# Graph layer and expert network on one core: the Clifford product behind the degree product, and a node table stored in partition order

## What was changed

The degree products come first in TensorE's queue and the Clifford product behind them. On DVE the gate of the relations moves from before the one-hots to between their first and second pair of halves, and the fills of two small rows move to the front. On ACT the sums of x's first two chunks stand ahead of the steps that wait for the gate. Node n's row of the table is now (n mod 128) * 49 + n div 128, so that the seven rows that a partition stores of a chunk lie one behind the other; one more DVE operation turns the source indices into rows, and the gathers wait for it.

```diff
 # SyncE
-hv = htab.rearrange("(t p) c -> p t c", p=P)
+hv = htab.rearrange("(p t) c -> p t c", t=NT)
 for c in range(XC):
     sp.wait_ge(hs_dve, c + 1)
     sp.wait_ge(hs_act, c + 1)
     sp.dma_start(hv[:, c * XN:(c + 1) * XN, :], xall[:, c * XN:(c + 1) * XN, :]).then_inc(tab_h, 16)
 ...
 # GpSimd, ahead of the first gathers of nodes
 pool.wait_ge(w2_mm, 1)
-pool.wait_ge(ld_src, 16)
+pool.wait_ge(src_rows, 1)
 ...
 # ScalarE
+early = min(2, XS // XN)
 ...
+sums_of(0)
 act.wait_ge(gsum, 1)
 s_.activation(egate[0:RT, :], gate[0:RT, :], ACT.Exp, scale=-1.0).then_inc(gexp, 1)
-sums_of(0)
+for c in range(1, early):
+    sums_of(c)
 act.wait_ge(gated, 1)
 ...
-for c in range(1, XS // XN):
+for c in range(early, XS // XN):
     sums_of(c)
 ...
 # TensorE
-pe.wait_ge(cl_ready, 1 + 2 * len(NEG))
-for m in range(3):
-    for k in range(2):
-        last = pe.matmul(AGG[0:M3, m, 0:D], km[:, k, m * M3:(m + 1) * M3], UT[:, k, :],
-                         start=k == 0, stop=k == 1)
-last.then_inc(w2_mm, 1)
 pe.wait_ge(oh_done, 1)
 with pe.Fori(0, HIT) as i:
     ...
+pe.wait_ge(cl_ready, 1 + 2 * len(NEG))
+for m in range(3):
+    for k in range(2):
+        last = pe.matmul(AGG[0:M3, m, 0:D], km[:, k, m * M3:(m + 1) * M3], UT[:, k, :],
+                         start=k == 0, stop=k == 1)
+last.then_inc(w2_mm, 1)
 ...
 # VectorE
+for g in range(NG):
+    if END[g] > BEGIN[g]:
+        v.memset(orow[:, BEGIN[g]:END[g]], float(origin[g]))
+        v.memset(lrow[:, BEGIN[g]:END[g]], float(span[g] - W))
 dve.wait_ge(ld_src, 16)
 v.tensor_scalar(lo_i, src[:, :], P - 1, None, ALU.bitwise_and)
 link(v.tensor_scalar(hi_i, src[:, :], 7, None, ALU.logical_shift_right))
 v.tensor_copy(lo_b, lo_i)
+v.scalar_tensor_tensor(out=src[:, :], in0=lo_i, scalar=NT, in1=hi_i, op0=ALU.mult, op1=ALU.add).then_inc(src_rows, 1)
 v.tensor_copy(hi_b, hi_i).then_inc(bins, 1)
-dve.wait_ge(ld_rel, 48)
-link(v.tensor_tensor(rprod[0:RT, :, :], rel[0:RT, :, :], gwb[0:RT, 0:D].unsqueeze(1).to_broadcast([RT, 4, D]), ALU.mult))
-link(v.reduce_sum(gate[0:RT, :], rprod[0:RT, :, :], AX.X))
-v.tensor_scalar(gate[0:RT, :], gate[0:RT, :], gbc[0:RT, :], None, ALU.add).then_inc(gsum, 1)
 ...
-onehots(0, first)
+onehots(0, first // 2)
+dve.wait_ge(ld_rel, 48)
+link(v.tensor_tensor(rprod[0:RT, :, :], rel[0:RT, :, :], gwb[0:RT, 0:D].unsqueeze(1).to_broadcast([RT, 4, D]), ALU.mult))
+link(v.reduce_sum(gate[0:RT, :], rprod[0:RT, :, :], AX.X))
+v.tensor_scalar(gate[0:RT, :], gate[0:RT, :], gbc[0:RT, :], None, ALU.add).then_inc(gsum, 1)
+onehots(first // 2, first)
 dve.wait_ge(gexp, 1)
 ...
-for g in range(NG):
-    if END[g] > BEGIN[g]:
-        v.memset(orow[:, BEGIN[g]:END[g]], float(origin[g]))
-        v.memset(lrow[:, BEGIN[g]:END[g]], float(span[g] - W))
```

More of the change, by code:

```diff
@@ L232, in build @@
         oh_far = sem("type_distances")
+        src_rows = sem("src_to_table_rows")
         x_stats = sem("x_stats")
```

## The computation

```python
# x (6250, 256); src, dst, edge_type (100000,), dst sorted; relation_emb (500, 256)
def gnn(h, src, dst, edge_type):                  # h = layernorm(x)
    m = clifford_linear(h[src] * r[edge_type], msg_w, msg_b)
    gate = sigmoid(r[edge_type] @ gate_w.T + gate_b)
    norm = maximum(deg_src[src] * deg_dst[dst], 1.0) ** -0.5
    h_agg = segment_sum(m * gate * norm, dst)
    return clifford_linear(h + h_agg, upd_w, upd_b)

def ffn(x):                                       # x = layernorm(x), 8 experts
    w = softmax(x @ Wr + br)
    y = (relu(bn2(relu(bn1(x @ W1 + b1)) @ W2 + b2)) @ Wo + bo)
    return (y * w).sum(over experts)

x = x + gnn(layernorm(x), src, dst, edge_type)
x = x + ffn(layernorm(x))
```

## The kernel as it stood

| | |
|---|---|
| time, median of 3 runs | 1969.09 us (1968.08 to 1969.21) |
| profiled execution, its own time | 1968.35 us |
| span of its profile | 1966.5 us |
| busy: PE, PE weight loads | 1867.5 us (95%), 1689.2 us (86%) |
| busy: POOL, ACT, DVE | 1405.1 us (71%), 1005.1 us (51%), 787.6 us (40%) |
| 27 to 111 us: PE busy, granted clock | 76.84 of 84 us, 0.53 |
| 240 to 300 us: PE busy, granted clock | 48.10 of 60 us, 0.89 |
| 400 to 1600 us: PE busy, granted clock | 1200 of 1200 us, 1.00 |

### One profiled run, no edit

One profiled execution on the slowest core, in us unless ns is written; L12 is line 12 of the kernel. 1 busy time (PEld: TensorE's weight loads), 2 busy tenths in 40 slices (PEclk: granted clock), 3 DMA queues, 4 the chain that ended last, 5 costly groups with the idle time before them and its releaser, 6 DMA issues.

```text
span 1966.5 us, 35243 instructions
## 1 busy us (share of the span) xinstructions
PE 1867.5 (95%) x13045; PEld 1689.2 (86%) x13046; DVE 787.6 (40%) x1833; ACT 1005.1 (51%) x2286; POOL 1405.1 (71%) x1410
## 2 busy tenths in 40 slices
PE   5837978999999999999999999999999999999998
PEld 4827977989989989988998998998998998998888
DVE  6964333343333433334334333343343333343342
ACT  3734644555545545545555455555555554553445
POOL 3867777777777777777777777777777777777600
PEclk8557989999999999999999999999999999999999
DMA  8166434434434434434434434444443443443400
GB/s 242 52 223 213 125 106 121 125 103 125 124 104 125 126 102 124 124 103 127 123 104 125 124 107 121 126 113 115 125 124 102 127 124 103 126 111 106 105 12 6
DMA packets 97137, 232.32 MB, mean 118 GB/s; under 512 B 24748, under 2 KB 45482, under 8 KB 97055
## 3 DMA queue, kind: packets, MB, share of 16 engines
q0 software_dynamic: 66336, 184.06, 35.1%
q1 hardware_dynamic: 29904, 46.21, 7.5%
q10 hardware_dynamic: 815, 1.16, 0.2%
HBM read 217.90 MB, written 13.44 MB: 118 GB/s over the span
## 4 chain that ended last, share of the span: by engine, by line
PE 86%; POOL 6%; issue 3%; DVE 3%; DMA 0%; ACT 0%; SPq 0%; DVEq 0%; POOLq 0%
PE z L750 33%; PE y L780 17%; PE agg L795 16%; PE pr L804 9%; POOL H L404 4%; PE y L726 3%; PE y L717 2%; POOL R L404 2%; PE y L678 2%; DVE H L933 2%; PE z L702 1%; PE y L738 1%; PE y L718 1%; PE y L772 1%; DVE big L973 0%
## 5 line engine op out<-in xcount | busy, mean ns | idle before, releaser
L404 POOL DMA_INDIRECT H<-h_table,src x784 | 768.3, 980 | 246.8 <-issue 244.7
L404 POOL DMA_INDIRECT R<-r_table,typ x598 | 624.4, 1044 | 201.3 <-issue 199.8
L588 ACT ACTIVATE h<-z,bns 128x256 f32<-128x256 f32 (+1 forms) x864 | 416.6, 539 | 622.1 <-PE z L750 619.5
L1137 DVE SCALAR_TENSOR_TENSOR acc<-y,wg,acc 128x256 f32<-128x256 f32 x392 | 173.5, 480 | 679.8 <-PE y L780 679.5
L795 PE MATMUL agg<-S,H 128*86 128x64 f32 x4704 | 396.3, 242 | 0.7 <-issue 0.7
L795 PEld LDWEIGHTS agg<-S,H 128*86 128x86 f32 x4704 | 392.3, 159 | 1.9 <-issue 1.2
L750 PE MATMUL z<-hT,big 128*128 128x256 f32 (+1 forms) x1728 | 384.8, 366 | 1.9 <-ACT h L588 1.9
L780 PE MATMUL y<-big,h 128*128 128x256 f32 x1568 | 378.2, 382 | 1.7 <-DVE lg L1100 1.6
L750 PE MATMUL z<-h,big 128*128 128x256 f32 (+1 forms) x1728 | 375.9, 360 | 0.4
L750 PEld LDWEIGHTS z<-h,big 128*128 128x128 f32 x1728 | 305.3, 191 | 36.8 <-ACT h L588 1.0
L780 PEld LDWEIGHTS y<-big,h 128*128 128x128 f32 x1568 | 291.3, 190 | 42.1 <-issue 1.9
(11 more groups left out here) (161 smaller groups left out, 1070.3 us busy)
## 6 DMA issues: line engine op xcount, KB each, us to landing
H<-h_table,src POOLq DMA_INDIRECT x784, 2.8
tb<-in_typ_row SPq DMA_DIRECT2D x24, 448.0 KB
R<-r_table,typ POOLq DMA_INDIRECT x598, 2.8
h_table<-big SPq DMA_DIRECT2D x7, 910.0 KB
big<-in_x SPq DMA_DIRECT2D x7, 896.0 KB, 10.9
big<-in_w SPq DMA_DIRECT2D x8, 768.0 KB, 4.5
acc<-in_x SPq DMA_DIRECT2D x22, 256.0 KB, 5.4
out<-acc SPq DMA_DIRECT2D x22, 256.0 KB
```

Of the source, the lines that this page charges most:

```text
L404: pool.indirect_dma_start(out=to[:, b * DX:(b + 1) * DX], out_offset=None, in_=tab, in_offset=bass.IndirectOffsetOnAxis(ap=ix[:, J * SB + ...
L588: last = s_.activation(o[:, m, 0:wide_], z_[:, m, 0:wide_], ACT.Relu, bias=bns[:, l, 1, c:c + 1], scale=bns[:, l, 0, c:c + 1])
L1137: last = v.scalar_tensor_tensor(out=acc[:, g % 3, t, :], in0=b[:, t * D:(t + 1) * D], scalar=wg[:, t, e_:e_ + 1], in1=acc[:, g % 3, t, :], ...
```

## Forecast, written ahead of the run

The prediction took the startup chain to the first node gather, then gathers and TensorE, to set the pace; 11.3 us from the degrees plus 4 us from the stores made 15.3 us, giving 1954 us, range 1948 to 1961 us.

## Timing with the edit

New time over old: 0.9926, so faster.

| | before | after |
|---|---|---|
| time, median | 1968.59 us (1967.8 to 1969.21, 4 runs) | 1953.77 us (1952.06 to 1956.37, 4 runs) |
| ratio of the times | | 0.9926, 95% interval 0.9909 to 0.9943 |
| profiled execution, its own time; span | 1968.35; 1966.5 us | 1955.06; 1953.0 us |
| DVE reads the finished degrees at | 110.37 us | 99.64 us |
| first store of the node table issued at | 113.54 us | 102.82 us |

One execution, of the kernel with the gate put back in front, took 3147.53 us at a granted clock of 0.57 and is left out; all other times here are of fast runs.

The account below looks back on a forecast made before the run.

Parts of the forecast that it names:

- The late start of the degrees on TensorE: Degree loop: VectorE's 8.84 us idle with both buffers full, TensorE sitting behind the Clifford product, would go.
- The wait for the gate's weights: VectorE ahead of the one-hots: its 3.43 us idle for the gate's weights would go, the gate running between one-hots.
- the added operation to cost 0.95: VectorE ahead of the one-hots: one new operation over 128 x 784 would take about 0.95 us.
- The degrees, 11.3 us forecast: End of the degree loop: 3.43 + 8.84 - 0.95 = 11.3 us earlier.
- The stores were given 4 us: Node-table stores, 27 us before: longer runs would save half of GpSimd's 8.26 us wait, 4 us.
- the long runs might spread worse over the DMA engines: Node-table stores: half as long again, 13.5 us more, giving 1971 us; chance of slower overall 0.03.
- GpSimd's gathers of relation rows shift along with the degrees: GpSimd before the node gathers: relation gathers move with the degrees, so stores can save up to the 8.26 us wait.
- the lower end of the range: Whole kernel: 1948 us, if the stores gave 8 us.
- the startup's gain reaches the end: After the first node gather at 141.34 us: gathers, then TensorE set the pace, so startup gains arrive nearly whole.

## Looking back

### Why the prediction was right, and where a step of it missed

The kernel became 14.8 us faster, 1953.77 us, because its first gather of node-table rows starts 15.15 us earlier, and two things did most of that. The larger is the place of the Clifford product in TensorE's queue: put back alone in front, it makes the degrees (the count of how often each node is a source) end 8.57 us later and the kernel take 8.3 us longer. The other is the length of the stored runs: with the rows of a partition still together, but stored in runs of 1040 bytes, the stores took 28.3 us instead of 22.3 and the kernel 5.7 us longer. With the old order of rows put back as a whole, and the added operation gone with it, the kernel took 3.8 us longer.

The product, the old table and the gate's old place, each put back alone, make the first node gather start 8.25, 3.48 and 1.73 us later, 13.46 us together; the other 1.7 us of the 15.15 were not taken apart. The moved sums on ScalarE and the moved fills were not put back alone. The sums cannot have moved the degrees, for which ScalarE waited 24.12 us before and 28.16 us after; what they did to the storing of the relation table is open. The fills stood behind the scaling of the table before, at 124.6 to 125.5 us, and off its path.

- **The late start of the degrees on TensorE was forecast at 8.84 us, the idle time of VectorE in the trace before.** The mechanism was right: with the product back in front VectorE was idle for 8.58 us and the degrees ended 8.57 us later. TensorE did not pace the loop there: from 40 to 96 us of the kernel before, VectorE was busy for 53.95 of 56 us and TensorE for 50.36. What counted was that a product with late inputs stood at the head of an in-order queue, and both buffers of the loop filled up behind it. Behind the degrees the product took 3.82 us, and its result was first read some 18 us later. That the number came back so closely is partly chance. With the product in front but the gate between the one-hots, VectorE stopped at 18.75 us instead of 20.64, and the product began at 19.98 us instead of 22.49: GpSimd's six sign turns, for which it waits, took 3.8 us in that run, and 6.5 us in the kernel before, where the first three ran beside one-hots.

- **The wait for the gate's weights was forecast to give 3.43 us, and the added operation to cost 0.95.** The sum of the two, 2.48 us, was too high: putting the gate back in front cost 1.75 us. The wait ends when a transfer lands, at 11.9 to 12.0 us, so whatever comes later ahead of it only shortens it. In that run the wait was 1.85 us: the source indices came 0.57 us later than in the profile before (6.39 against 5.82), the operations on them took 0.85 us longer with the added one, and the weights landed 0.16 us sooner, and 3.43 - 0.57 - 0.85 - 0.16 is 1.85. The added operation took 0.97 us by itself, and with it the one-hots started 3.89 us behind the indices instead of 2.78. Why the indices came later in all the changed kernels, by 0.4 to 0.7 us, is open.

- **The degrees, 11.3 us forecast, 10.73 measured.** The difference, 0.6 us, is nearly the later landing of the source indices, which was 0.73 us in the profile after (6.55 against 5.82).

- **The stores were given 4 us, as half of a wait of 8.26 us, for want of a rate.** They took 27.1 us before and 22.3 us after, 4.8 us less. The gain is in the engines' rate, 20.5 to 25.3 GB/s for one engine on the same 6.52 MB with 1008 packets instead of 6382. That the long runs might spread worse over the DMA engines and make the kernel slower, which was named as a risk, did not happen.

- **The step that failed: that GpSimd's gathers of relation rows shift along with the degrees, which would leave room for 8 us from the stores.** They ended at 125.88 us instead of 133.09, only 7.2 us earlier while the degrees moved by 10.7. Their start moved by only 2.8 us, from 41.90 to 39.08. The relation table was issued for storing 11.0 us earlier (27.77 instead of 38.78), but into a stretch in which the DMA engines were still loading: their busy share from there to the first gather was 0.92, against 0.41 before. The first gather from the table started 11.3 us behind the issue instead of 3.1; that the loads held it up is read from these shares, and no run tried it. After that most gathers took 2.4 to 2.8 us beside VectorE's one-hots, and nearly all 0.94 to 0.99 us behind them. So the room was 4.0 us from the degrees' shift alone (from 129.9, the old completion of the table moved by 10.7, to 125.9, the end of the relation gathers), and the stores used it up: the table was complete at 125.14 us, and GpSimd went on to the nodes without a wait. By luck the half that was guessed was nearly the whole room; the lower end of the range, 8 us from the stores (1949.8 us by the forecast's own terms, put down as 1948), could not have come. That a faster store would now gain nothing is read from this trace; no kernel was run for it.

The storing of the relation table and the first gather from it, before and then after, from the timelines of ACT and POOL:

```profile
38.11 0.67 ACTq L486 DMA_DIRECT2D r_table<-hxT  x1
41.90 1.22 POOL L404 DMA_INDIRECT R<-r_table,typ  x1 [19.46 <-issue]
...
27.49 0.28 ACTq L491 DMA_DIRECT2D r_table<-hxT  x1
39.08 1.84 POOL L405 DMA_INDIRECT R<-r_table,typ  x1 [17.23 <-issue]
```

- **That the startup's gain reaches the end was right.** In the kernel before and in four kernels with one part put back (the product, the table, short runs, the gate), the median time differs from the changed kernel's by what the start of the first node gather differs, to within 0.5 us. So close an agreement is partly luck: in the six profiled executions the stretch from that gather to the end of the span took 1823.3 to 1828.2 us, and single executions of one kernel scatter by 4 to 5 us (1952.06 to 1956.37 after, 1967.34 to 1972.69 before). Terms smaller than that were read from the traces, not from the times.

A gather, which takes its row numbers from an SBUF tile, took 2.42 us at 66.31 us of the kernel after, beside one-hots, and 0.95 us at 61.51 us, when VectorE was at its one-input statistics. The Trainium skill, "SBUF — State Buffer", section "Who interferes with whom", says that a VectorE instruction with two SBUF inputs contends with a GpSimd instruction that reads SBUF. The trace agrees, as the one-hots read two tiles.

### What to carry to other kernels

Put the work whose inputs come last behind the loop that feeds the critical chain, even where it is short: at the head of an in-order queue its wait becomes everyone's wait, here 8.6 us for 4 us of work. When a transfer sits on the path and the DMA engines are full, count packets as well as bytes (here 6382 instead of 1008 cost 4.8 us on the same 6.52 MB), and lay the table out so that a partition's rows form one run, if the readers can take any order. Before crediting the whole of a wait, look at what ends second, and whether that moves too: here the gathers that ended second moved by 7.2 us while the degrees moved by 10.7.

### What the runs showed of the hardware that was not expected

The degree loop ran at the same pace at both levels of TensorE's clock. This is the window of the kernel before from 40 to 96 us: busy time of each engine with its instructions, then the granted clock, DMA share and GB/s.

```profile
40.00:96.00 56.00, 50.36 (x516) 46.85 (x514) 53.95 (x53) 44.06 (x153) 47.70 (x22) 0.50 0.19 51
```

The same window of the kernel after:

```profile
40.00:96.00 56.00, 50.39 (x518) 47.02 (x517) 54.01 (x53) 30.14 (x99) 49.30 (x23) 1.00 0.19 52
```

At 0.50 (1.2 GHz) 516 matmuls were recorded in 50.36 us of busy time and at 1.00 (2.4 GHz) 518 in 50.39; VectorE was busy for 54 of the 56 us in both. In the kernel before TensorE had stood idle until 22.49 us, and its clock fell from 1.00 (27 to 32 us) to 0.54 (32 to 36 us); in the kernel after it began at 13.30 us and kept 1.00 through this window. The profile's clock rows alone would suggest that the clock helped the startup; the traces show no gain in the degrees from it, since with the product put back in front, again at 0.50 in this window, they ended 8.57 us later, just the 8.58 us of idle time. Other work does follow the clock: a weight load of the relation product (125 x 128, f32) in the kernel after took 0.33 us at 0.50 (129.97 us) and 0.19 us at 1.00 (142.90 us).
